# Two attentions on one core: maxima rows by block transposes, grouped values, a reordered first attention

## The edit

In `attn0`, the second spread of query pieces is issued after row 0 of the first chunk, the weights' load after row 1, and the weights' splits run inside the units 41, 43, ... 51. In `qkv1` and `attn1`, values are stored in DRAM per group, with their columns of ones, and loaded by one transfer. A row of maxima in `attn1` is turned in 32 by 32 blocks on VectorE, then sent in four transfers of four 128-byte runs; the first two rows are read in the ordinary order.

```diff
 class Attn0Plan:
+    splits = range(starts[CHUNKS] + 1, starts[CHUNKS] + 13, 2)
 def attn0:
+    splits = [(weights, n) for weights in prefetch for n in range(len(weights.parts()))]
     # GpSimd
-            for weights in prefetch:
-                for n in range(len(weights.parts())):
+            for u, (j, kt) in enumerate(plan.units):
+                if u in plan.splits:
+                    weights, n = splits[plan.splits.index(u)]
                     weights.split_low(pool, n)
-            for u, (j, kt) in enumerate(plan.units):
     # SyncE
-            for weights in prefetch:
-                weights.load(sp)
-            spread_pieces(sp, a, qs, ks, slice(EARLY0, H0 // 2), slice(0, T), False, spread[2])
             for j, (g, c) in enumerate(plan.chunks):
+                if j == 1:
+                    spread_pieces(sp, a, qs, ks, slice(EARLY0, H0 // 2), slice(0, T), False, spread[2])
+                if j == 2:
+                    for weights in prefetch:
+                        weights.load(sp)
                 sp.wait_ge(ring_used, SLOTS + ring["rows", j] + 1)
     # ScalarE
-            for weights in prefetch:
-                for n in range(len(weights.parts())):
-                    weights.split_high(act, n)
+                if u in plan.splits:
+                    weights, n = splits[plan.splits.index(u)]
+                    weights.split_high(act, n)
 def qkv1:
-        v = m.sb("v", [P, 2, 2, G1 * D1], F16)
+        v = m.sb("v", [P, 2, G1, VL + D1], F16)
-                        sp.dma_start(a["v1_scr"][bass.ds(t, 1), :, :, :].rearrange("o p e g -> p (o e) g"),
+                        sp.dma_start(a["v1_scr"][:, :, bass.ds(t, 1), :].rearrange("g p o w -> p (g o) w"),
                                      v[:, j % 2, :, :]).then_inc(v_stored[j % 2], 16)
+            pool.memset(v[:, :, :, D1:VL], 1.0).then_inc(ones_set, 1)
 def attn1:
-        mx = m.sb("mx", [P, TILES])
+        mx = m.sb("mx", [P, CHUNKS, BLOCK])
+        mxT = m.sb("mxT", [P, CHUNKS, BLOCK])
-        row_first = m.sb("row_first", [P, plan.STEPPED, P, CT])
+        def row_runs(h, c, t):
+            at = c * CHUNK + t * P
+            return a["row_scr"][h:h + 1, at:at + P].rearrange("o (b q) -> (o b) q", q=BLOCK)
+        def turned_rows(c, t):
+            return mxT[t:P:BLOCK, c, :]
             # load_v
-                for e, at in ((0, 0), (1, VL)):
-                    sp.dma_start(v[:, g % 2, :, at:at + D1],
-                                 a["v1_scr"][:, :, e, g * D1:(g + 1) * D1].rearrange("t p d -> p t d")) \
-                      .then_inc(v_in[g % 2], 16)
+                sp.dma_start(v[:, g % 2, :, :], a["v1_scr"][g, :, :, :]).then_inc(v_in[g % 2], 16)
             # send_row
-                sp.dma_start(a["row_scr"][h:h + 1, c * CHUNK:(c + 1) * CHUNK].rearrange("o (t p) -> p (o t)", p=P),
-                             mx[:, CT * c:CT * c + CT], allow_slow_non_contiguous=True).then_inc(row_out[c % 2], 16)
+                for t in range(CT):
+                    sp.dma_start(row_runs(h, c, t), turned_rows(c, t)).then_inc(row_out[c % 2], 16)
             # VectorE, reduce_max
-                    dve.tensor_reduce(mx[:, CT * c:CT * c + CT], part[:, CT * c:CT * c + CT, :], AX.X, ALU.max,
-                                      negate=True).then_inc(mx_ready, 1)
+                    dve.tensor_reduce(mx[:, c, 0:CT], part[:, CT * c:CT * c + CT, :], AX.X, ALU.max,
+                                      negate=True).then_inc(mx_made, 1)
+                    dve.wait_ge(mx_made, h * CHUNKS + c + 1)
+                    dve.transpose(mxT[:, c, :], mx[:, c, :]).then_inc(mx_ready, 1)
             # VectorE, subtract_max: the branch for h == 0 and c < plan.STEPPED, which read row_first, is gone
             # ScalarE, first two rows
-                act.dma_start(a["first_scr"][c, :, :], mx[:, CT * c:CT * c + CT]).then_inc(row_out[c % 2], 16)
-                act.wait_ge(row_out[c % 2], 16)
-                act.dma_start(row_first[:, c, :, :].rearrange("k p t -> k (p t)"),
-                              bcast(a["first_scr"][c:c + 1, :, :].rearrange("o p t -> o (p t)"), [P, CHUNK])) \
-                   .then_inc(row_in[c], 16)
+                for t in range(CT):
+                    act.dma_start(row_runs(0, c, t), turned_rows(c, t)).then_inc(row_out[c % 2], 16)
+                act.wait_ge(row_out[c % 2], 16 * CT)
+                at = slice(c * CHUNK, (c + 1) * CHUNK)
+                act.dma_start(row[:, at], bcast(a["row_scr"][0:1, at], [P, CHUNK])).then_inc(row_in[c], 16)
-        pe.wait_ge(blank, 2)
-                        pe.wait_ge(v_in[g % 2], 32 * (g // 2 + 1))
+                        pe.wait_ge(v_in[g % 2], 16 * (g // 2 + 1))
 def program:
-    a["v1_scr"] = nc.dram_tensor("v1_scr", (TILES, P, 2, G1 * D1), F16, kind="Internal").ap()
-    a["first_scr"] = nc.dram_tensor("first_scr", (2, P, CT), F32, kind="Internal").ap()
+    a["v1_scr"] = nc.dram_tensor("v1_scr", (G1, P, TILES, VL + D1), F16, kind="Internal").ap()
```

More of the change, by code:

```diff
@@ L1360, in qkv1 @@
         v_low = m.sem("v_low")
+        ones_set = m.sem("ones_set")
         stored = [m.sem("stored0"), m.sem("stored1")]
@@ L1381, in store_heads @@
                                  qk[:, b, heads, e, :]).then_inc(stored[b], 16)
+            sp.wait_ge(ones_set, 1)
             with sp.Fori(0, PARTS // 2) as i:
@@ L1431, in _ @@
                         dve.wait_ge(v_high, t + 1)
-                        dve.scalar_tensor_tensor(out=v[:, j % 2, 1, :], in0=qkv_ps[:, n, :], scalar=1 / W_SCALE,
-                                                 in1=v[:, j % 2, 0, :], op0=ALU.mult, op1=ALU.subtract) \
-                           .then_inc(v_low, 1)
+                        dve.scalar_tensor_tensor(out=v[:, j % 2, :, VL:VL + D1],
+                                                 in0=qkv_ps[:, n, :].rearrange("p (g d) -> p g d", g=G1),
+                                                 scalar=1 / W_SCALE, in1=v[:, j % 2, :, 0:D1], op0=ALU.mult,
+                                                 op1=ALU.subtract).then_inc(v_low, 1)
                         dve.wait_ge(v_low, t + 1)
@@ L1471, in _ @@
                         act.wait_ge(v_stored[j % 2], (i * 2 + j // 2) * 16 + 16)
-                        act.activation(v[:, j % 2, 0, :], qkv_ps[:, n, :], ACT.Copy, scale=1 / W_SCALE) \
-                           .then_inc(v_high, 1)
+                        act.activation(v[:, j % 2, :, 0:D1], qkv_ps[:, n, :].rearrange("p (g d) -> p g d", g=G1),
+                                       ACT.Copy, scale=1 / W_SCALE).then_inc(v_high, 1)
                     if rotated is not None:
@@ L1507, in _ @@
                         ins.then_inc(rot_turned, 1)
+BLOCK = 32
 class Attn1Plan:
@@ L1602, in attn1 @@
         max_used = m.sem("max_used")
+        mx_made = m.sem("mx_made")
         mx_ready = m.sem("mx_ready")
@@ L1638, in send_row @@
                 sp.wait_ge(mx_ready, h * CHUNKS + c + 1)
-                sp.dma_start(a["row_scr"][h:h + 1, c * CHUNK:(c + 1) * CHUNK].rearrange("o (t p) -> p (o t)", p=P),
-                             mx[:, CT * c:CT * c + CT], allow_slow_non_contiguous=True).then_inc(row_out[c % 2], 16)
+                for t in range(CT):
+                    sp.dma_start(row_runs(h, c, t), turned_rows(c, t)).then_inc(row_out[c % 2], 16)
             def read_row(h, c):
-                sp.wait_ge(row_out[c % 2], 16 * (CHUNKS // 2 * h + c // 2 + 1))
+                sp.wait_ge(row_out[c % 2], 16 * CT * (CHUNKS // 2 * h + c // 2 + 1))
                 at = slice(c * CHUNK, (c + 1) * CHUNK)
@@ L1729, in _ @@
             pool.wait_ge(blank, 1)
-            pool.memset(v[:, :, :, D1:VL], 1.0).then_inc(blank, 1)
+            pool.memset(mx[:, :, :], 0.0).then_inc(blank, 1)
             pool.wait_ge(blank, 2)
@@ L1741, in mask_row @@
                     pool.wait_ge(shifted, 2 + (h - 1) * PU + (c + 1) * (c + 2))
[L1742 to L1745, removed]
+                row_of = row[:, c * CHUNK:(c + 1) * CHUNK].rearrange("k (t p) -> k t p", p=P)
                 pool.tensor_tensor(rowm[:, c, :, :], row_of,
@@ L1828, in subtract_max @@
                 for s, off in spans:
[L1829 to L1839, removed]
+                    ins = dve.tensor_tensor(
+                        shift[:, u % 2, s, off:CHUNK], score_ps[:, u % 2, s, off:CHUNK],
+                        bcast(row[:, c * CHUNK + off:(c + 1) * CHUNK].rearrange("p (o t) -> p o t", o=1),
+                              [P, s.stop - s.start, CHUNK - off]), ALU.add)
                 ins.then_inc(shifted, 1)
```

## What the kernel has to compute

```python
x = x + 0.5 * L0_ffn(layernorm(x))          # routed low-rank update
x = x + L0_attn(layernorm(x))               # 16 heads of 16, 2 key/value heads, causal softmax
x = x + 0.5 * L0_ffn(layernorm(x))
x = x + 0.5 * L1_ffn(layernorm(x))          # 8 experts of 128, top 2, and a shared one
x = x + L1_attn(layernorm(x))               # 16 heads of 128, 4 key/value heads, rotary, causal softmax
x = x + 0.5 * L1_ffn(layernorm(x))

# an attention, per head, with g the head's key/value group:
p   = softmax(causal(q[h] @ k[g].T * scale), axis=-1)
out = (p @ v[g])        # then all heads @ Wo
```

## The kernel as it stood

| | before |
|---|---|
| time, median of 3 (lowest to highest) | 2241.56 us (2238.05 to 2251.99) |
| profiled execution: time, span | 2241.38 us, 2239.6 us |
| TensorE matmul busy | 1973.7 us (88%) |
| VectorE busy | 1646.0 us (73%) |
| ScalarE busy | 1152.1 us (51%) |
| GpSimd busy | 1024.5 us (46%) |
| DMA packets, of these under 512 B | 207040, 128556 |
| VectorE, subtraction with a contiguous row (L1836) | x376, mean 822 ns |

### Its profile

How to read it: one execution, slowest core, us unless ns; L and a number is a source line. 1 busy time by engine, 2 the same in 40 slices (tenths; PEclk the granted TensorE clock), 3 DMA queues, 4 the chain that set the end, 5 groups by cost and what they waited for, 6 DMA issues and landing times. The chain is left out here.

```text
span 2239.6 us, 43859 instructions
## 1 busy us (share of the span) xinstructions
PE 1973.7 (88%) x16576; PEld 1203.4 (54%) x16576; DVE 1646.0 (73%) x3552; ACT 1152.1 (51%) x1706; POOL 1024.5 (46%) x918
## 2 busy tenths in 40 slices
PE   4679999998679979976899989998998999988998
PEld 4322323334555544442566667666676667777565
DVE  6568989884665678876888878887787788612655
ACT  3435677775335323322566666666675667710332
POOL 0020000011015326653688878887787788910222
PEclk8658999999779989997999999999999999999899
DMA  1250000000020015453677888878886775261000
GB/s 50 64 118 1 2 1 1 2 2 9 7 95 1 1 39 150 124 157 90 107 77 77 78 110 79 75 76 102 77 75 76 77 69 65 49 245 76 1 20 19
DMA packets 207040, 142.27 MB, mean 64 GB/s; under 512 B 128556, under 2 KB 181692, under 8 KB 201984
## 3 DMA queue, kind: packets, MB, share of 16 engines
q1 hardware_dynamic: 206272, 139.15, 39.8%
q10 hardware_dynamic: 576, 0.53, 0.1%
HBM read 76.06 MB, written 46.53 MB: 55 GB/s over the span
## 5 line engine op out<-in xcount | busy, mean ns | idle before, releaser
L1763 POOL TENSOR_TENSOR attn_low<-attn_prob,attn_high 128x1024 f16<-128x1024 f32 (+2 forms) x448 | 604.7, 1370 | 167.2 <-ACT attn_prob L1882 138.4
L1882 ACT ACTIVATE attn_high<-attn_shift 128x1024 f16<-128x1024 f32 (+2 forms) x448 | 320.4, 715 | 327.6 <-DVE attn_shift L1836 236.1
L1934 PE MATMUL attn_o_ps<-attn_v,attn_high 128*128 128x129 f16 x2176 | 393.9, 221 | 24.5 <-POOL attn_low L1763 14.4
L1935 PE MATMUL attn_o_ps<-attn_v,attn_high 128*128 128x128 f16 x2176 | 394.0, 222 | 5.7 <-issue 5.6
L1936 PE MATMUL attn_o_ps<-attn_v,attn_low 128*128 128x129 f16 x2176 | 393.1, 220 | 1.2 <-issue 1.1
L872 DVE TENSOR_REDUCE attn_part<-attn_ring_ps 128x1 f32<-128x512 f32 (+3 forms) x576 | 340.7, 653 | 57.1 <-PE attn_ring_ps L969 30.8
L1791 DVE TENSOR_REDUCE attn_part<-attn_max_ps 128x1 f32<-128x512 f32 x384 | 262.2, 685 | 99.1 <-PE attn_max_ps L1898 61.0
L938 ACT ACTIVATE attn_prob<-attn_score_ps 128x1024 f32<-128x1024 f32 (+3 forms) x320 | 269.0, 898 | 115.4 <-PE attn_score_ps L999 114.8
L1836 DVE TENSOR_TENSOR attn_shift<-attn_score_ps,attn_row 128x1024 f32<-128x1024 f32 (+1 forms) x376 | 303.9, 822 | 20.8 <-PE attn_score_ps L1914 18.1
L1882 ACT ACTIVATE attn_prob<-attn_shift 128x1024 f32<-128x1024 f32 (+2 forms) x448 | 315.9, 705 | 0.0
L1898 PE MATMUL attn_max_ps<-attn_kk,attn_q 128*128 128x512 f16 (+3 forms) x640 | 228.4, 359 | 53.1 <-DVE attn_part L1791 21.0
(11 more groups left out here) (215 smaller groups left out, 3124.7 us busy)
## 6 DMA issues: line engine op xcount, KB each, us to landing
qk_scr<-qkv_qk SPq DMA_DIRECT2D x80, 256.0 KB
attT_scr<-attn_attT SPq DMA_DIRECT2D x64, 256.0 KB, 3.2
attn_row<-row_scr SPq DMA_DIRECT2D x62, 256.0 KB
attn_q<-qk_scr SPq DMA_DIRECT2D x15, 1024.0 KB, 16.1
wo_attT<-attT_scr SPq DMA_DIRECT2D x15, 1024.0 KB, 10.5
v_scr<-qkv_v SPq DMA_DIRECT2D x16, 256.0 KB
attn_v<-v_scr SPq DMA_DIRECT2D x8, 512.0 KB, 13.9
f_wqkv_raw<-in_wqkv SPq DMA_DIRECT2D x1, 3072.0 KB
```

Source lines behind the costliest of these rows:

```text
L1763: ins = pool.tensor_tensor(low[:, u % plan.RING, s, off:CHUNK], prob[:, u % 2, s, off:CHUNK], high[:, u % plan.RING, s, off:CHUNK], ALU.su ...
L1882: ins = act.activation(out, shift[:, u % 2, s, off:CHUNK], ACT.Exp, scale=SCALE)
L1934: pe.matmul(o_ps[:, t, 0:VO], ph, vh, start=start, stop=False, skip_group_check=True)
L1935: pe.matmul(o_ps[:, t, 0:D1], ph, vl, start=False, stop=False, skip_group_check=True)
```

## Forecast, written ahead of the run

TensorE and VectorE together were taken to bound the first attention, TensorE the second. Net 9 us in the first and 4, 4 and 5 us in the second sum to 22 us off 2241.56: 2219 us, range 2201 to 2236.

## Measured

Change in run time: -3.7%.

| | before | changed |
|---|---|---|
| time, median of 4 (lowest to highest) | 2246.77 us (2238.05 to 2252.71) | 2159.58 us (2151.99 to 2163.09) |
| ratio, 95% interval | | 0.9626 [0.9589, 0.9662] |
| profiled execution: span | 2239.6 us | 2150.3 us |

What follows compares the result with a forecast made beforehand.

Steps and rivals of the forecast that it cites:

- later rows come early enough mostly: Second attention, rows after the first ones: mostly early enough already, so faster rows and value loads net nothing against 64 transposes.
- 4 for row 0: Start of second attention: row 0 as sixteen 128-byte runs lands in about 3 us instead of 7.4, saving 4 us.
- 4 for subtractions: Second attention's start: strided subtraction of 1024 elements takes 2.0 us, contiguous ones average 0.8; four or five save 4 us.
- 5 for rows 2 and 3: Second attention, head 0: rows 2 and 3 travel the same slow way as row 0; 5 us saved.
- the forecast's 0.8: Second attention: average time in us of contiguous subtractions, set against 2.0 us for the strided one of 1024 elements.
- 9 us net: First attention: 14 us saved on row 0, 7 us charged for converting weights inside units, 2 us for TensorE's clock.
- The 15.1 us wait: First attention's start: TensorE waits until 148.6 us for row 0, whose transfers queue behind weights and the second spread.
- The 2 us for leaving the lower clock level sooner: First attention: a steadier TensorE may leave its half clock a little sooner, 2 us saved.
- Block transposes and values: Second attention: 64 extra block transposes on VectorE use up what faster rows and value loads give; nothing net.
- not 0.3: Second attention, not-faster-or-slower case: transposes at some 0.3 us each all land on the path, costing 19 us.

## Looking back

### Why the forecast of 2219 us was 59 us too high

The main cause of the measured gain is that 62 transfers of 512 single 4-byte values to DRAM are gone from the second attention. For up to some ten microseconds after such a send, other transfers and signals between engines came late. With these sends added to the changed kernel, for nobody to read, the time rose from about 2159 to 2219.61 us; with only the old row path put back it rose to 2194.72 us. With rows made nearly as late as before by a detour (three extra copies of each row in DRAM), but without single values, it stayed at 2163.79 us.

- **The step that failed: "later rows come early enough mostly", so nothing net after the first head.** The forecast priced a send by its own row: does anyone wait for it? From the first masked row of head 1 to the output projection the kernel before took 879 us and the changed one 821 us, so the term put at nothing was 58 us. The question about the row had been answered rightly: with the detour, rows came 4.6 us later in the median, and the stretch took 821 us too. With the old rows put back it took 849 us, with the old sends added 875 us. So a send is also traffic, which the forecast left out. The single values are quick in the packet records, about 9 ns each; what follows is not. In the kernel before, the rate of all DMA was at some 15 to 40 GB/s from the fourth to the tenth microsecond after a send's values, as a mean over the 62 sends. Query loads landed in 16.1 us before and in 5.0 after, and the queue's busy share fell from 70% to 31% for the same bytes.
- **The engines stalled without needing the data.** In such stretches TensorE's signals reached VectorE late: 38 of 640 by over 1 us before the change, none after. With the added sends VectorE once waited 4.99 us for matmuls that were long done, and TensorE stood 3.03 us. Over the whole stretch from head 1 on, TensorE's idle time fell from 53 to 15 us, and its time at 1.2 GHz, the lower of its two clock levels, from 29 to 3.5 us: 0.63 us for a matmul of 512 columns at that level against 0.38. In the profile this looked harmless: many small idle times, spread over all engines and put down to "issue", to a transfer of an earlier layer or to a neighbour.
- **Start of the second attention: sum about right, terms not.** 13 us were forecast (4 for row 0, 4 for subtractions, 5 for rows 2 and 3), and by the first masked row of head 1 the traces show 12; that the sum fits is partly luck. Row 0 gave next to nothing: it was to land in 3 us and took 7.8 (before: 7.4). A value load of 1 MB, issued 1.6 us ahead of it, was still on its way, as such loads took 8.4 us in the median; that it is the reason is not shown. Rows 2 and 3 of that head, sent alone, took 3.2 and 3.8 us. Also, the first two rows had not been single values, but 128 runs of 16 bytes. The subtraction of 1024 elements fell from 2.00 to 1.23 us; the forecast's 0.8 was a mean over several shapes, and the eight subtractions concerned gave 2.6 us. Most came from row 2, whose mask was ready 10 us sooner, as its send took 9.4 us before. With the detour, which makes these two rows late again, the start lost 7 us.
- **First attention: size about right, one term not shown.** 9 us net were forecast. With its old order put back the kernel took 2167.74 us, 8 us more than the changed one. The 15.1 us wait is gone, and part of it is paid back where ScalarE converts weights among the units: TensorE busy 16.5 and 17.9 of 20 us there, where it had been 19.1 and 19.5 before. The 2 us for leaving the lower clock level sooner are shown by no run: that level's first stretch ended 41 us after the start of the stage in one execution of the changed kernel, 59 us after it in another, and 56 us with the old order.
- **Block transposes and values: right as nothing.** 64 transposes take 13.6 us of VectorE in all (0.21 us each, not 0.3), beside a TensorE that bounds the stage. The old value layout put back gave 2158.83 us.

One send stands alone in the trace of the kernel before, with nothing else on the queue (row 2 of head 0, and the read that waits for it):

```profile
1041.72 0.37 SPq L1639 DMA_DIRECT2D row_scr<-attn_mx  x1
...
1051.17 0.34 SPq L1646 DMA_DIRECT2D attn_row<-row_scr  x1
```

Its packets lie between 1042.62 and 1043.00; its completion let the read go 8 us later.

The Trainium skill bears on this in "DMA: Bandwidth & Descriptors", section "Specifications": below 512 B a transfer does not reach line rate, as the DMA engine reads, modifies and writes. No run here shows that mechanism. The runs agree that small pieces can be dear, but not all pieces below 512 B were: runs of 128 bytes and loads in pieces of 256 bytes cost nothing that can be seen here. Runs of 4 bytes cost 0.6 us of kernel time per send where the old rows were put back (36 us for 62 sends), and 1 us where sends were added (60 us for 62), and the price fell on others. "Perfetto Trace Analysis", section "DMA Instruction — HWDGE (DVE, Sync)" of the Trainium skill, says that a transfer's signal waits until its writes are confirmed, with a surprisingly long delay where the target is HBM. The lone send above agrees: 8 us from its last packet to the read that its signal released.

Some things stay open. Why the signals of compute engines are held up along with the DMA writes cannot be read from these traces; only that they come together. The loads of instructions were stretched too: of 71 loads of 16 KB during the second attention 22 took over 2.5 us before, up to 7.9, and none over 1.5 in the changed kernel; whether engines waited for them is not shown. Why an added send cost more than one put back was not tried. On the chip where the old paths were put back the parts add up to some 44 us (36 for rows, 8 for the first attention) of about 49 measured, and 54 us were measured on another; whether the old value loads cost the rest when they meet old sends was not tried. For the 87 us of the first measurement no part was taken out by itself.

### What to carry to other kernels

Look for transfers with runs of a few bytes to DRAM, and price them by what else moves in the ten microseconds after them, not by who waits for their data. A busy DMA share that does not fit the bytes moved is the sign (70% here against 31% for the same 76 MB), or landing times of large loads that are several times longer than the same load takes when alone (16.1 us against 5.0); turning the tile on an engine first, so that runs become 128 bytes, was enough here. And a wait that the profile puts down to "issue" or to an unrelated transfer, at the same moments on several engines, belongs in the sum.

### What the hardware showed that was not expected

- After a 2 KB send of 4-byte runs the DMA queue moved 1 to 8 GB/s for seven to eight microseconds in two kernels' traces, with a store or a row's read under way that took 9 and 13 us to land instead of 2 to 3. As a mean over the 62 sends of the kernel before, the rate stood at some 15 to 40 GB/s from the fourth to the tenth microsecond after the values, and at about 200 GB/s in the thirteenth.
- In the same stretches signals from TensorE to VectorE came 3.2 and 4.8 us late, and one issue of a transpose on SyncE's queue took 8.41 us instead of some 1.3.
- The kernel before took 2246.77, 2208.61 and 2213.35 us in three measurements; the changed one 2159.58 and 2159.76 in two. That kernels which stall on DRAM writes differ more from chip to chip is a guess from these five medians.
